# Half images with one of them mirrored, convolutions as four 64x64 products at a time, own rows picked by 0/1 products, one first-layer term on GpSimd

### Which function is being tuned?

```python
def basic_block(x, w1, w2, stride=1, ds=None):
    out = relu(conv3(x, w1, stride) * BN_S)
    out = conv3(out, w2, 1) * BN_S
    identity = conv1x1(x, ds, stride) * BN_S if ds is not None else x
    return relu(out + identity)

def L0(x):
    x = basic_block(x, e0b0c1, e0b0c2)                 # 128 x 128
    x = basic_block(x, e0b1c1, e0b1c2)
    f0 = x
    x = basic_block(x, e1b0c1, e1b0c2, 2, e1b0ds)      # 64 x 64
    x = basic_block(x, e1b1c1, e1b1c2)
    f1 = x
    x = basic_block(x, e2b0c1, e2b0c2, 2, e2b0ds)      # 32 x 32
    x = basic_block(x, e2b1c1, e2b1c2)
    x = (relu(deconv2(x, dec0w) * BN_S) + f1) * BN_S
    x = (relu(deconv2(x, dec1w) * BN_S) + f0) * BN_S
    return x

def L1(x):                                             # offsets from a 3x3 convolution, then a bilinear
    offsets = conv3(x, w_off) + b_off                  # deformable 3x3 convolution
    return deform_conv(x, offsets, w_def)

x = x + L0(group_norm(x, 32))
x = x + L1(group_norm(x, 32))
```

### Which lines change?

The image is laid out by halves: rows 0 to 63 on partitions 0 to 63, and rows 127 down to 64, mirrored, on the other 64. The first four convolutions run in 4 steps of 16 rows in each half, 8 from the upper end of the half (region A) and 8 from its lower end (region B). For each of the four terms of a step there are three row taps, and for each tap four 64x64 products over 512 columns: two halves times two regions, each on its own quarter of the array. Region B swaps the two halves with each convolution. Rows that a product needs and that do not lie next to the others in the ring of terms come as a product of their own over 64 columns; ScalarE copies those that lie on the other partitions (`seam`, `cross`). The term v4 is made by GpSimd, the other three by VectorE, and GpSimd also makes all of `u4`. The half-size and quarter-size layers take nine taps of four 64x64 products for a pair of tiles, and their shortcut is computed ahead. In dec1, the own rows are collected in five PSUM banks by products with 0/1 matrices (`picks`), after zeroing products. Cores of the lower half of the image run on a mirrored copy of the second network's weights, and their output is turned on the host.

The diff, cut to its core:

```diff
...
 K = 3
 TAPS = K * K
-PAIRS = H0 // 2
-X_HALO = 2
+OWN_HALO = 4
+OWN_KINDS = SHARES // 2
 PAIRED = ["e0b0c1", "e0b0c2", "e0b1c1", "e0b1c2"]
 TERMS = 4
 V1, V2, V3, V4 = range(TERMS)
-INNER, OUTER = (V2, V3), (V4, V1)
-MAIN, BESIDE = range(2)
 CHUNK = 8
-CHUNKS_OF = PAIRS // CHUNK
+ROWS = H0 // 2
+CHUNKS_OF = ROWS // (2 * CHUNK)
...
+        X = m("xm", [P, ROWS + 1, W0 + 2])
         U4_AT = m.at
-        u4 = m("u4", [P, len(PAIRED), TERMS, 2, P])
+        u4 = m("u4", [P, len(PAIRED), TERMS, K, CH])
+        seam = m("seam", [P, 2, TERMS, PAIR_W])
+        cross = [m(f"cross{region}", [P, TERMS, PAIR_W]) for region in range(2)]
...
+        def ring_at(n, region):
+            slot = n % TERM_RING
+            return CHUNK * (TERM_RING - 1 - slot if region else slot)
+        def ring_terms(n, v):
+            a, b = ring_at(n, REGION_A), RING_ROWS + ring_at(n, REGION_B)
+            return view(terms[:, v, a, 0:1], ((b - a) * PAIR_W, 2), (PAIR_W, CHUNK), (1, PAIR_W))
+        def term_rows(n, region, dy):
+            i, p = divmod(n, CHUNKS_OF)
+            first, swapped = ROWS - CHUNK * (p + 1) if region else CHUNK * p, i % 2 == 1
+            runs = []
+            for k in range(CHUNK):
+                r = first + dy + k
+                there = REGION_B if r >= ROWS // 2 else REGION_A
+                if r < 0:
+                    continue
+                if r == ROWS:
+                    runs.append([seam[:, i % 2], None, k, 1])
+                elif swapped and there != region:
+                    runs.append([cross[region], None, k, 1])
+                else:
+                    at = ring_at(CHUNKS_OF * i + (ROWS - 1 - r if there else r) // CHUNK, there) + r % CHUNK + RING_ROWS * there
+                    if runs and runs[-1][1] is not None and runs[-1][1] + runs[-1][3] == at:
+                        runs[-1][3] += 1
+                    else:
+                        runs.append([None, at, k, 1])
+            return runs
...
+        def main_terms(eng, n, vs):
+            i, p = divmod(n, CHUNKS_OF)
+            if i == 0:
+                eng.wait_ge(normed, p + 1)
+            elif i % 2:
+                eng.wait_ge(odd_taken, CHUNKS_OF * (i - 1) + p + 1)
+                eng.wait_ge(even_taken, CHUNKS_OF * (i - 1) + p + 1)
+            else:
+                eng.wait_ge(x_relu, CHUNKS_OF * (i // 2 - 1) + p + 1)
+            if n == CHUNKS_OF:
+                eng.wait_ge(pads_cleared, 1)
+            before = n - TERM_RING
+            if before >= 0:
+                eng.wait_ge(even_made, before + (2 if before % CHUNKS_OF < CHUNKS_OF - 1 else 1))
+                if before in EDGE_STEPS:
+                    eng.wait_ge(edges_outer, EDGE_STEPS.index(before) + 1)
+            settled(eng)
+            for v in vs:
+                a, c, op = term_sources(source(i), p, v)
+                eng.tensor_tensor(ring_terms(n, v), a, c, op).then_inc(main_made[v], 1)
...
-            def main_products(n, v, to, start):
-                i, first = n // CHUNKS_OF, n % TERM_RING * CHUNK
+            def term_products(n, v, to, d, start):
+                i, p = divmod(n, CHUNKS_OF)
+                for region in range(2):
+                    dy = -d if region else d
+                    for g, top in enumerate((True, False)):
+                        swapped = region == REGION_B
+                        row = 1 - g if swapped and i % 2 else g
+                        col = 1 - g if swapped and not i % 2 else g
+                        ky = 1 + dy if top else 1 - dy
+                        part, out_part = (HI if row else LO), (HI if col else LO)
+                        for edge, at, k, n_rows in term_rows(n, region, dy):
+                            of = edge[part, v, :] if edge is not None else terms[part, v, at:at + n_rows, :]
+                            mm = pe.matmul(to[out_part, region, PAIR_W * k:PAIR_W * (k + n_rows)], u4[part, i, v, ky, :], of,
+                                           start=start, stop=not start, skip_group_check=True)
+                return mm
+            def products(n, v, to, start):
+                i, p = divmod(n, CHUNKS_OF)
                 if n % CHUNKS_OF == 0:
                     pe.wait_ge(u_made, i + 1)
                 pe.wait_ge(main_made[v], n + 1)
                 settled(pe)
-                pe.matmul(by_rows(to, PAIR_W), u4[:, i, v, MAIN, :], terms[:, v, first:first + CHUNK, :], start=start, stop=False,
-                          skip_group_check=True)
...
+            def inner(n):
+                for v, to, taken, made in ((V2, odd_banks(n), odd_taken, m2_made), (V3, even_banks(n), even_taken, m3_made)):
+                    if n >= 2:
+                        pe.wait_ge(taken, n - 1)
                         settled(pe)
-                    main_products(n, v, to, True)
-            def inner_beside(n):
-                beside_products(n, V2, odd_bank(n)).then_inc(m2_made, 1)
-                beside_products(n, V3, even_bank(n)).then_inc(m3_made, 1)
+                    products(n, v, to, True).then_inc(made, 1)
             def outer(n):
-                for v, to, seed, made in ((V4, odd_bank(n), minus_made, odd_made), (V1, even_bank(n), plus_made, even_made)):
+                for v, to, seed, made in ((V4, odd_banks(n), minus_made, odd_made), (V1, even_banks(n), plus_made, even_made)):
                     pe.wait_ge(seed, n + 1)
                     settled(pe)
-                    main_products(n, v, to, False)
-                    beside_products(n, v, to).then_inc(made, 1)
+                    products(n, v, to, False).then_inc(made, 1)
...
+            def halving(layer, src, level, ready):
+                own = w3s[:, CONVS.index(layer)]
+                for pair in range(level.pairs):
+                    at = PE_AT[layer] + 2 * pair
+                    bank_free(at)
+                    bank_free(at + 1)
+                    for ky in (1, 2, 0):
+                        ready(pair, ky)
+                        for kx in range(K):
+                            for region in range(2):
+                                first = level.rows - CHUNK * (pair + 1) if region else CHUNK * pair
+                                for g, part in enumerate((LO, HI)):
+                                    r0 = 2 * first + (2 - ky if g else ky - 1)
+                                    skip = 1 if r0 < 0 else 0
+                                    rows = src[part, r0 + 2 * skip:r0 + 2 * CHUNK - 1:2, kx:kx + 2 * level.side - 1:2]
+                                    to = tile_of(at + region, level)[(LO, HI)[g ^ region], skip:]
+                                    mm = pe.matmul(to, own[part, ky, kx, :], rows, start=ky == 1 and kx == 0,
+                                                   stop=ky == 0 and kx == K - 1, skip_group_check=True)
                     mm.then_inc(pe_tiles, 2)
...
+            def plain(layer, src, gap, level, prev, shortcuts=0):
+                own = w3s[:, CONVS.index(layer)]
+                for pair in range(level.pairs):
+                    at = PE_AT[layer] + 2 * pair
+                    if shortcuts:
+                        pe.wait_ge(shortcut_made, shortcuts - level.pairs + pair + 1)
+                    else:
+                        bank_free(at)
+                        bank_free(at + 1)
+                    for d in (0, -1, 1):
+                        if d == 0:
+                            emptied(prev, 2 * pair + 2)
+                        elif d == -1 and pair == 0:
+                            pe.wait_ge(seams, SEAM_AT[prev])
+                            settled(pe)
+                        elif d == 1 and pair < level.pairs - 1:
+                            emptied(prev, 2 * pair + 4)
+                        elif d == 1 and gap:
+                            pe.wait_ge(crossings, CROSS_AT[prev])
+                            settled(pe)
+                        for kx in range(K):
+                            for region in range(2):
+                                first = level.rows - CHUNK * (pair + 1) + gap if region else CHUNK * pair
+                                dy = -d if region else d
+                                for g in range(2):
+                                    row = g ^ 1 if region and gap else g
+                                    col = g ^ 1 if region and not gap else g
+                                    ky = 1 - dy if g else 1 + dy
+                                    skip = 1 if first + dy < 0 else 0
+                                    rows = src[(LO, HI)[row], first + dy + skip:first + dy + CHUNK, kx:kx + level.side]
+                                    mm = pe.matmul(tile_of(at + region, level)[(LO, HI)[col], skip:], own[(LO, HI)[row], ky, kx, :],
+                                                   rows, start=d == 0 and kx == 0 and not shortcuts, stop=d == 1 and kx == K - 1,
+                                                   skip_group_check=True)
```

(213 more changed lines are left out.)

680 lines of the change are left out of this document (299 added, 381 removed).

### What did one profiled run look like?

How to read it: one execution, slowest core, us unless ns; L and a number is a source line. 1 busy time by engine, 2 the same in 40 slices (tenths; PEclk the granted TensorE clock), 3 DMA queues, 4 the chain that set the end, 5 groups by cost and what they waited for, 6 DMA issues and landing times.

```text
span 588.4 us, 5884 instructions; the slowest of 8 cores (585.2 to 588.4 us)
## 1 busy us (share of the span) xinstructions
PE 527.5 (90%) x1874; PEld 291.3 (50%) x1874; DVE 336.1 (57%) x580; ACT 262.0 (45%) x341; POOL 25.9 (4%) x33
## 2 busy tenths in 40 slices
PE   0799999999999999999999997984997679989996
PEld 0654444444444444343344444831644568878884
DVE  2697887888867777740006620059537784666310
ACT  1255556445465444442322301357339766675210
POOL 4000000000000000017000000000002100000000
PEclk9999999999999999999999999998796887989898
DMA  8500550000000000172000000000310000000001
GB/s 232 169 1 1 165 169 2 0 1 0 1 0 2 0 2 0 54 232 86 0 0 1 1 0 1 0 2 0 74 30 15 16 2 1 0 17 1 18 21 22
DMA packets 12887, 19.69 MB, mean 33 GB/s; under 512 B 9274, under 2 KB 10394, under 8 KB 11576
## 3 DMA queue, kind: packets, MB, share of 16 engines
q1 hardware_dynamic: 12568, 17.71, 10.3%
q10 hardware_dynamic: 288, 1.57, 1.0%
HBM read 16.71 MB, written 1.49 MB: 31 GB/s over the span
## 4 chain that ended last, share of the span: by engine, by line
PE 82%; DVE 5%; ACT 4%; DMA 4%; issue 3%; POOL 1%; SPq 0%; DVEq 0%; ACTq 0%
PE psum L720 19%; PE psum L712 18%; PE psum L825 7%; PE psum L813 7%; PE psum L1043 6%; PE psum L997 6%; PE psum L766 5%; PE psum L882 3%; PE psum L853 3%; DMA x_raw<-x 3%; PE psum L955 2%; PE psum L836 2%; PE psum L820 2%; ACT dist L1312 1%; PE psum L1019 1%
## 5 line engine op out<-in xcount | busy, mean ns | idle before, releaser
L720 PE MATMUL psum<-terms_beside,u 128*128 128x512 f32 x256 | 126.5, 596 | 4.8 <-issue 4.6
L712 PE MATMUL psum<-terms,u 128*128 128x512 f32 x256 | 125.7, 593 | 0.9 <-DVE terms L1484 0.5
L720 PEld LDWEIGHTS psum<-terms_beside,u 128*128 128x128 f32 x256 | 47.4, 190 | 70.4 <-issue 70.3
L712 PEld LDWEIGHTS psum<-terms,u 128*128 128x128 f32 x256 | 48.3, 190 | 62.1 <-issue 60.8
L1158 ACT ACTIVATE terms_beside<-terms 64x2048 f32<-64x2048 f32 x24 | 45.8, 1910 | 60.4 <-DVE terms L1484 60.4
L997 PE MATMUL psum<-hat,win 128*128 128x144 f32 x256 | 48.6, 329 | 3.8 <-DVE val L511 2.0
L997 PEld LDWEIGHTS psum<-hat,win 128*128 128x128 f32 x256 | 42.8, 209 | 10.5 <-issue 9.2
L1312 ACT ACTIVATE dist<-psum 128x1024 f32<-128x1024 f32 x36 | 36.8, 1032 | 21.8 <-PE psum L955 21.6
L882 PE MATMUL psum<-zeros 128*128 128x256 f32 x100 | 30.0, 461 | 16.9 <-DMA x_raw<-x 16.9
L1682 DVE TENSOR_SCALAR dist<-dist 128x1024 f32<-128x1024 f32 x36 | 26.5, 735 | 26.9 <-ACT dist L1312 26.8
L1484 DVE TENSOR_TENSOR terms<-xm 128x512 f32<-128x512 f32 x64 | 39.9, 691 | 1.5 <-ACT xm L1146 1.5
(11 more groups left out here) (178 smaller groups left out, 657.9 us busy)
## 6 DMA issues: line engine op xcount, KB each, us to landing
raw<-x SPq DMA_DIRECT2D x4, 1024.0 KB, 12.2
x_raw<-x SPq DMA_DIRECT2D x3, 1024.0 KB, 12.2
w3s<-w SPq DMA_DIRECT2D x1, 2304.0 KB, 14.8
later_w4s<-w ACTq DMA_DIRECT2D x1, 1152.0 KB, 7.4
w3hs<-w3h SPq DMA_DIRECT2D x1, 1152.0 KB, 7.7
x_raw<-x SPq DMA_DIRECT2D x2, 512.0 KB, 16.7
out<-outt SPq DMA_DIRECT2D x6, 128.0 KB, 2.8
woffs<-woff SPq DMA_DIRECT2D x1, 576.0 KB, 16.2
```

Source lines behind the costliest of these rows:

```text
L712: pe.matmul(by_rows(to, PAIR_W), u4[:, i, v, MAIN, :], terms[:, v, first:first + CHUNK, :], start=start, stop=False, skip_group_check=True)
L720: return pe.matmul(to, u4[:, n // CHUNKS_OF, v, BESIDE, :], terms_beside[:, n % BESIDE_RING, v, :], start=False, stop=True, skip_group_che ...
```

### How long did it take before?

| | |
|---|---|
| time, median of 3 runs | 590.33 us (590.19 to 590.93) |
| span of the profiled execution | 588.4 us, core 5 |
| spans of the 8 cores | 585.2 to 588.4 us |
| TensorE busy | 527.5 us (90%) |
| VectorE busy | 336.1 us (57%) |
| ScalarE busy | 262.0 us (45%) |
| GpSimd busy | 25.9 us (4%) |
| mean granted TensorE clock, core 5 | 0.960 |

### Faster or slower?

Faster: a run takes 14.8% less time than it did.

The kernel after takes 503.42 us (median of 5 runs) against 590.33 us before. The ratio of the two is 0.852, with a 95% interval of 0.850 to 0.854: 87 us less. The forecast was 548 us, with a range from 520 to 588, so the direction was right and the size too small by half. The profiled execution has a span of 501.8 us (588.4 before).

A forecast was written before the change was run, and what follows sets the result against it. TensorE was taken to bound the first four convolutions; 590 - 15 (products) - 10 (waits) - 14 (half-size) - 6 (halving) + 3 (quarter-size) - 3 (own rows) + 3 (GpSimd sharing) = 548 us, between 520 and 588.

The forecast's parts named there:

- TensorE bounds the stage: First four convolutions, about 25 to 263 us: TensorE busy nearly throughout, two products holding 218 us of the chain.
- The price of a group, 0.955 us: First four convolutions: 192 groups at 0.955 us, read from L766's first 5.73 us, make 183 us, 35 less.
- 20 us for the products that are cut at the ring's end, the seam and the middle: First four convolutions: 56 groups with a long and a one-row part, which queues for its quadrant; 20 us guessed.
- The slower case of the forecast: One-row parts block every product behind them: cut groups cost 130 us instead of 20, total 658 us; slower given 0.08.
- 10 us from fewer waits: First four convolutions: about 10 us less waiting between steps, as copies to terms_beside disappear and steps have twice the work.
- 3 us for GpSimd's sharing with VectorE: GpSimd's term, about 12 us for each step, should hide; sharing with VectorE costs perhaps 3 us.
- Half-size layers -14: Half-size layers and shortcut: 80 products, 69 us, become 54 groups and four short ones, 55 us: 14 less.
- stride-2 -6: Halving layer (half-size stride-2 convolution): goes from 22.8 to 17 us, 6 less.
- Quarter-size layers +3: Quarter-size layers: products save 3 us, but one pair of tiles waits for eviction and seam copies, +6; net +3.
- Own rows -3: End of dec1: own rows leave VectorE (three of 2.88 us each) but return as products, 3 us less.
- the forecast 22: First four convolutions' saving: groups 35 less, cuts 20 more, waits about 10 less, GpSimd's sharing perhaps 3 more.
- the start and the tail: Kernel's beginning and end: forecast to stay as they were, no change in time.

### Why the forecast had the direction right and the size too small

The forecast was 548 us and the kernel takes 503.4. Two steps of the forecast carry the error: it priced a group of four 64x64 products at 0.955 us, where it takes 0.86, and it put 20 us on the products that are cut in two, which cost nothing. A third, smaller one is 6 us of waits in the quarter-size layers that did not come.

The main cause is that four 64x64 products run at a time at the full rate. The first four convolutions, called the stage below, had 256 products of 128x128, of which the 128 beside products were half zeros, at 0.86 us each. They now have 192 groups of four 64x64 products, and a group also takes 0.86 us: 220 us of products became 165, and the stage went from 234.3 to 174.9 us. When all four products of a group were put on two quarters of the array, the stage behind its first group took 329.1 us instead of 169.7 and the kernel 664.8 us. The smaller layers fit the same account, though no run changed them alone: the half-size convolutions are 54 groups in 45.62 us without a pause, 0.85 us each.

The forecast's steps, point by point:

- **TensorE bounds the stage: right.** It was busy nearly throughout before, and from 47.32 us to the end of the stage it never stops now. With the copies of the kernel before cut to one element each from the fourth chunk on, that kernel still took 583.6 us, 8 us less.
- **The price of a group, 0.955 us: too high, it is 0.86.** It was read as a sixth of a stretch of 5.73 us with six groups in the stride-2 layer, and six groups at 0.86 are 5.2 us. Two things are in the rest. The products of this layer, which read every second column, are slower by themselves: on each quarter the records, two to a product, start 0.45 to 0.47 us apart, against 0.43 in the first four convolutions after, which makes some 0.4 us of the stretch. Products of the whole array that read the same way, those of the shortcut (L820), take 0.915 us each in the kernel before, and those of the plain convolution next to them (L825) 0.86:

```profile
290.43 2.58 PE psum L825 x6
...
295.58 1.83 PE psum L820 x4
```

  And the kernel before makes TensorE wait for its own products in the middle of each pair of tiles, which the trace has in the weight loads, 2.0 us in two pieces:

```profile
PEld psum L766 <- PE psum L766: 2.0, 2, 1.0
```

  Between the products this leaves a pause of 0.2 us. That reading every second column is the reason for the slower pace is argued from these rows; no run changed it alone. The price made 192 groups 18 us too dear, and the 54 of the half-size layers 6.
- **20 us for the products that are cut at the ring's end, the seam and the middle: wrong, it is 0.** The forecast feared that a one-row part waits for the quarter that its long part holds and stops all behind it. With 288 more products cut, the kernel took 503.9 us, and with all 544 cut, 504.0, against 503.4. The columns stay the same in sum, and so does the time. The count of 56 cut groups, 40 in both regions and 16 in one, was right; what failed is their price. The slower case of the forecast, 658 us, rested on this and falls with it.
- **10 us from fewer waits: too much, about 4.** Outside of its products the stage had 14 us before and has 10 now, all of them ahead of 47.3 us. The change takes the copies away, which are worth 8 us in the kernel before, but pays at the start, where steps are twice as large: TensorE waits 4.2 us for ScalarE's seam copies behind four norm operations, 8.1 us together, then runs at a mean granted clock of 0.60 for 7.55 us, where the kernel before had filling products and held 1.00.
- **3 us for GpSimd's sharing with VectorE: 0 in the total.** With the term back on VectorE the kernel took 503.6 us. GpSimd's term neither brought nor cost time in all. It does slow VectorE where both work, as feared, chiefly at the start.
- **Half-size layers -14 and stride-2 -6: measured -19.3 and -7.0.** The mechanism was right. In the half-size layers 54 groups took 45.6 us instead of 51.6, a wait of 2.4 us at the end takes part of that back, and the same layers took 71.0 us before and not 69.
- **Quarter-size layers +3: measured -4.3.** The products of these layers save 5 us and not 3 (24.4 against 19.4 in the chain), and the waits grow by 0.8 us and not by 6. Nine groups take 4.14 us and the next nine begin 4.96 us after the first: the wait for the eviction is 0.8 us, and no wait for the seam copies stands in the chain.
- **Own rows -3: the stage around them became 1.5 us longer.** VectorE's sums are gone; there were two of 2.88 us and not three, with 1.05 us of a last one cut in pieces 6.8 us of the chain. But zeroing the banks (4.51 us) and the 0/1 products (1.88 and 2.31 us) stand in TensorE's chain now, 8.7 us. Without the 0/1 products the kernel took 501.1 us, 2.1 us less.

The first five points make up the missing time of the first stage: 18 of the price, 20 of the cuts and 3 of GpSimd, less 6 for waits, and 2 because the products before were 220 us and not 218. That is 37 us, the difference between the forecast 22 and the measured 59. The half-size layers add 5, the stride-2 layer 1 and the quarter-size layers 7; the own rows take 4 to 5 back, and the start and the tail, which the forecast left as they were, 2. In sum the forecast was 45 us too slow.

The Trainium skill, TensorEngine Tiling (Array Packing), section Tiling Modes, says that different tiles load weights and multiply in parallel. The trace agrees: 0.86 us for four, twice that when they share two tiles. The same page, section Restrictions and Gotchas, says that different row tiles cannot access the same PSUM bank at the same time. Here the two products of a region lie on different row tiles and write the two partition halves of one bank, and still four run in the time of one; the measurement decides. The Trainium skill, TensorE: Matmul & The Clock Gate, section The mechanism, says that matmuls start and end strictly in program order. By that, a one-row part that follows its long part on the same quarter would hold up the next quarter's product; the runs with cut products show 503.9 and 504.0 us against 503.4, so across quarters it does not bear out here.

### What carries over to other kernels?

Count the products' columns in units of the whole array: a 128x128 product with a quarter or a half of zero blocks can be split into 64x64 products on four quarters, and the time falls to the share of blocks that are not zero, in this kernel 192 of 256. Take the price of such a group from an unbroken stretch or from the product of the whole array, not from a layer that reads its columns in another way or that holds a wait of the engine for itself. Cutting a product of 512 columns into 448 and 64 cost nothing here, so awkward rows can come as parts of their own; how much smaller the parts may become was not measured. And compare the same core, or all eight, before a difference of 2 or 3 us between two traces is put down to a change.

### What did the runs show of the hardware?

- Four float32 products of 64x64 over 512 columns take 0.86 us together, as one of 128x128 does, also when two of them write one bank; on two quarters the four take 1.72 us (329.07 us for 191 groups after the first).
- 3,008 weight loads and as many matmul records in 171.4 us, 57 ns for each pair, did not slow TensorE (all products cut, 504.0 us).
- Two float32 products of 128x128 over 512 columns that read every second column take 1.83 us in the chain, three that read neighbouring ones 2.58 us: 0.915 against 0.86 each.
- A VectorE operation with two inputs over 1,024 columns, 1.22 us at the median, takes 2.90 to 2.94 us when GpSimd's operation of the same kind runs, and GpSimd's own goes from 1.91 to 2.96 us. The Trainium skill, SBUF — State Buffer, section SBUF: two separate sides, tells of a port pair that VectorE and GpSimd hold in turns for a whole instruction; the trace agrees: of two that start together, VectorE's took 1.23 us and GpSimd's 2.96, and VectorE's next one, which ended 1.1 us after GpSimd's, 2.94.
- One execution of one kernel gives its cores different clocks in the same stretch: the 28 bridging products of the kernel after took 6.15 us on five cores, at a granted clock of 1.00 on core 0, and 9.06 us on core 7, at 0.68, which is a mix of the two levels, 2.4 and 1.2 GHz, though TensorE was busy for 5.8 of the 8 us ahead of them on each core. With the 0/1 products left out, TensorE was busy for 1.35 of these 8 us, and they took 7.8 to 8.6 us on all eight.
